# An output product in four column tiles of 32, evicted 64 partitions at a time

**Profiler page.** How to read it: one execution, slowest core, us unless ns; L and a number is a source line. 1 busy time by engine, 2 the same in 40 slices (tenths; PEclk the granted TensorE clock), 3 DMA queues, 4 the chain that set the end, 5 groups by cost and what they waited for, 6 DMA issues and landing times.

```text
span 65.4 us, 723 instructions; the slowest of 8 cores (63.4 to 65.4 us)
## 1 busy us (share of the span) xinstructions
PE 62.6 (96%) x259; PEld 48.7 (74%) x259; DVE 30.1 (46%) x61; ACT 26.4 (40%) x50; POOL 0.8 (1%) x6
## 2 busy tenths in 40 slices
PE   5999999999999999999999999999999999999970
PEld 2226787888888888888888888888888888888510
DVE  3446989979999999978000000000000055005500
ACT  5315365177693600010000444414056655763570
POOL 5000000000000000000000000000000000000000
DMA  0599999999999950000000000000000000000000
GB/s 0 145 159 193 270 319 277 338 361 308 357 279 374 330 223 0 0 0 10 0 0 0 0 0 0 0 0 0 0 0 10 0 0 0 0 0 0 0 0 1
DMA packets 1945, 6.47 MB, mean 99 GB/s; under 512 B 484, under 2 KB 742, under 8 KB 1814
## 3 DMA queue, kind: packets, MB, share of 16 engines
q1 hardware_dynamic: 1942, 6.43, 32.5%
HBM read 6.43 MB, written 0.00 MB: 98 GB/s over the span
## 4 chain that ended last, share of the span: by engine, by line
PE 96%; ACT 1%; issue 0%
PE fc_ps L186 54%; PE fc_ps L234 16%; PE even_ps L234 11%; PE odd_ps L234 5%; PE odd_ps L245 4%; PE odd_ps L252 1%; PE even_ps L249 1%; PE odd_ps L272 1%; PE fc_ps L272 1%; ACT y_row L329 1%; PE odd_ps L249 1%
## 5 line engine op out<-in xcount | busy, mean ns | idle before, releaser
L186 PE MATMUL fc_ps<-onehot,w_hi 128*128 128x512 f32 x72 | 22.8, 418 | 0.0
L186 PE MATMUL fc_ps<-onehot,w_lo 128*128 128x512 f32 x72 | 21.9, 405 | 0.0
L186 PEld LDWEIGHTS fc_ps<-onehot,w_hi 128*128 128x128 f32 x72 | 14.6, 203 | 3.6 <-DVE onehot L341 0.3
L186 PEld LDWEIGHTS fc_ps<-onehot,w_lo 128*128 128x128 f32 x72 | 14.1, 196 | 3.2
L406 DVE SCALAR_TENSOR_TENSOR presum<-even_ps,bn_scale,x 128x256 f32<-128x256 f32 x4 | 1.8, 484 | 25.7 <-PE even_ps L234 25.7
L349 DVE TENSOR_TENSOR w_lo<-w_raw,w_hi 128x512 fp32r<-128x512 f32 (+1 forms) x21 | 12.6, 606 | 1.3 <-ACT w_hi L290 0.6
L294 ACT ACTIVATE w_hi<-w_raw 128x512 fp32r<-128x512 f32 x17 | 9.7, 623 | 6.6 <-DMA w_raw<-w_t 6.6
L341 DVE TENSOR_SCALAR onehot<-even_ps,cats 128x512 fp32r<-128x512 f32 x12 | 8.9, 744 | 0.9 <-PE even_ps L249 0.9
L280 ACT ACTIVATE h<-fc_ps,bn_shift,bn_scale 128x512 f32<-128x512 f32 x4 | 3.1, 780 | 9.4 <-PE fc_ps L186 9.4
L322 ACT ACTIVATE x<-presum,bn_shift 128x256 f32<-128x256 f32 x8 | 3.8, 508 | 4.0 <-DVE presum L406 4.0
L341 DVE TENSOR_SCALAR onehot<-odd_ps,cats 128x512 fp32r<-128x512 f32 x6 | 4.5, 742 | 0.0
(11 more groups left out here) (44 smaller groups left out, 28.4 us busy)
## 6 DMA issues: line engine op xcount, KB each, us to landing
w_raw<-w_t SPq DMA_DIRECT2D x4, 768.0 KB, 12.0
dense_w<-dense_t SPq DMA_DIRECT2D x1, 1536.0 KB, 16.9
w_raw<-w_t SPq DMA_DIRECT2D x3, 256.0 KB, 5.4
w_raw<-w_t SPq DMA_DIRECT2D x1, 512.0 KB, 7.1
w_raw<-w_t SPq DMA_DIRECT2D x1, 192.0 KB, 3.7
z_rows<-z_t SPq DMA_DIRECT2D x1, 96.0 KB, 2.1
w_raw<-w_t SPq DMA_DIRECT2D x1, 64.0 KB, 2.0
vectors<-bn_vectors SPq DMA_DIRECT2D x1, 35.0 KB, 14.5
```

Source lines behind the costliest of these rows:

```text
L186: return nc.tensor.matmul(fc1_ps[m][:, :], w[:, k, cols], onehot[:, k % SLOTS, :], start=first, stop=last)
```

**Timings so far.**

| what | value |
|---|---|
| device time, median of 3 runs | 67.26 us (67.22 to 67.53) |
| profiled execution, device time | 67.46 us |
| span of the profiled core | 65.4 us (cores 63.4 to 65.4) |
| granted clock | 1.0 on every core |
| PE busy | 62.6 us (96%) |
| DVE busy | 30.1 us (46%) |
| ACT busy | 26.4 us (40%) |
| POOL busy | 0.8 us (1%) |
| HBM read | 6.43 MB |

**Reference program.**

```python
oh = one_hot(z, 48).reshape(4096, 48 * 48)
x = relu(bn(oh @ w1.T + b1))            # 512 features
x = relu(bn(x @ w2.T + b2))             # 256 features
for i in range(2):
    r = x
    h = relu(bn(x @ rw1[i].T + rb1[i]))
    h = bn(h @ rw2[i].T + rb2[i])
    x = relu(h + r)
return (x @ wout.T + bout).reshape(-1)  # one number per row
```

**Change tried.** The output product of each half becomes two products of 128 rows of the batch, one in each of two tiles of 32 columns of TensorE; over both halves four tiles fill the 128 columns. The output vector stands in the first column of a tile of 32, and the other 31 are zero, written once by GpSimd before the vector is loaded. Each result so lands in partition 0, 32, 64 or 96. One eviction handles 64 partitions by 128 elements instead of 1 by 256, with the bias broadcast to 128 partitions, and a store takes two partitions, 32 apart. The load of the output vector moves behind that of the dense weights.

```diff
+Y_BLOCKS, Y_COLS = 4, 32
+Y_BLOCK = TB // Y_BLOCKS
+Y_OF_PART = Y_BLOCKS // PARTS
...
-        wout = sb("wout", [P, M2])
-        bout_sb = sb("bout_sb", [1, 1])
+        wout = sb("wout", [P, M2, Y_COLS])
+        bout_sb = sb("bout_sb", [P, 1])
...
-        y_row = sb("y_row", [1, TB])
+        y_sb = sb("y_sb", [P, Y_BLOCK])
...
-            sp.dma_start(wout[:, :], wout_t).then_inc(wout_in, 16)
-            sp.dma_start(bout_sb[:, :], bout).then_inc(bout_in, 16)
+            sp.dma_start(bout_sb[:, :], bout.partition_broadcast(P)).then_inc(bout_in, 16)
             sp.dma_start(dense_w[:, :, :], dense_t).then_inc(dense_in, 16)
-            for n, (cols, _, _) in enumerate(parts):
+            sp.wait_ge(wout_cleared, 1)
+            with nc.allow_non_contiguous_dma(reason="one weight per partition and feature block"):
+                sp.dma_start(wout[:, :, 0:1], wout_t).then_inc(wout_in, 16)
+            for n in range(PARTS):
+                rows = slice(n * Y_OF_PART * Y_COLS, (n + 1) * Y_OF_PART * Y_COLS, Y_COLS)
 
                 sp.wait_ge(y_ready, n + 1)
-                sp.dma_start(y[:, cols], y_row[:, cols]).then_inc(y_stored, 16)
+                sp.dma_start(y[n * Y_OF_PART:(n + 1) * Y_OF_PART, :],
+                             y_sb[rows, :]).then_inc(y_stored, 16)
...
+            nc.gpsimd.memset(wout[:, :, :], 0.0).then_inc(wout_cleared, 1)
...
                     pe.wait_ge(x_ready[BLOCKS], M2 * n + m + 1)
-                    end = nc.tensor.matmul(odd[0][0:1, cols], wout[:, m:m + 1],
-                                           x[BLOCKS][:, m, cols], start=(m == 0),
-                                           stop=(m == M2 - 1))
+                    for j in range(n * Y_OF_PART, (n + 1) * Y_OF_PART):
+                        rows = slice(j * Y_COLS, (j + 1) * Y_COLS)
+                        cols = slice(j * Y_BLOCK, (j + 1) * Y_BLOCK)
+                        end = nc.tensor.matmul(odd[0][rows, :Y_BLOCK], wout[:, m, :],
+                                               x[BLOCKS][:, m, cols], start=(m == 0),
+                                               stop=(m == M2 - 1))
                 end.then_inc(y_summed, 1)
...
-            for n, (cols, _, odd) in enumerate(parts):
+            for n, (_, _, odd) in enumerate(parts):
+                rows = slice(n * Y_OF_PART * Y_COLS, (n + 1) * Y_OF_PART * Y_COLS)
 
                 act.wait_ge(y_summed, n + 1)
-                nc.scalar.activation(y_row[:, cols], odd[0][0:1, cols], ACT.Identity,
-                                     bias=bout_sb[:, 0:1]).then_inc(y_ready, 1)
+                nc.scalar.activation(y_sb[rows, :], odd[0][rows, :Y_BLOCK], ACT.Identity,
+                                     bias=bout_sb[rows, 0:1]).then_inc(y_ready, 1)
```

More of the change, by code:

```diff
@@ L45 @@
 half = TB // PARTS
+Y_BLOCKS, Y_COLS = 4, 32
+Y_BLOCK = TB // Y_BLOCKS
+Y_OF_PART = Y_BLOCKS // PARTS
+assert Y_BLOCKS * Y_COLS == P
 BN_COLS = M1 + M2 + BLOCKS * 2 * M2
@@ L116, in mlp_kernel @@
         vectors_in = sem("vectors_in")
+        wout_cleared = sem("wout_cleared")
         wout_in = sem("wout_in")
@@ L440 @@
         "wout_t": columns(get("wout").reshape(-1)),
-        "bout": get("bout").reshape(1, 1),
+        "bout": get("bout").reshape(1),
     }
@@ L450 @@
             for name, a in arrays.items()]
-    out = nc.dram_tensor("y", (1, TB), F32, kind="ExternalOutput").ap()
+    out = nc.dram_tensor("y", (Y_BLOCKS, Y_BLOCK), F32, kind="ExternalOutput").ap()
     mlp_kernel(nc, *args, out)
```

**Outcome.** Run time went up by 1.2%.

The changed kernel took 68.13 us in the median of 4 runs (67.99 to 68.22), beside 67.28 us (67.22 to 67.53) for the kernel before: a ratio of 1.0117, 95% interval 1.0086 to 1.0149. It is slower by about 0.8 us.

What follows compares the result with a forecast made beforehand. TensorE was taken as the bound, its matmuls without a gap until 63.44 us. Minus 0.13 us for the eviction and minus 0.03 us for matmuls, store unchanged, gave about 67.1 us, 8 times in 10 between 66.8 and 67.45 us.

Steps and rivals of the forecast that it cites:

- The store taken as unchanged: Last store, behind the last eviction: two pieces of 512 bytes in place of one of 1 KB, no change in time.
- The matmul term: Output product behind the last x: between minus 0.2 and plus 0.1 us, weighed at minus 0.03 us.
- the prediction's estimate of 0.11 us: Output product: one record of 128 columns, against 0.22 us that a record of 256 adds in the dense layers.
- The loads of 32 columns: Output product: weight loads might no longer hide behind so short a stream, up to plus 0.1 us.
- the strongest way to slower: Tile matmuls drain between tiles, each of the last four paying some 0.27 us; about 0.5 us net, 67.7 us; slower 0.10.
- The eviction term: Last eviction, 256 elements in one partition to 128 in 64: at 1.06 ns each, minus 0.13 of 0.465 us.

**Why the prediction was wrong.**

The kernel before took 67.28 us and the changed one 68.13 us, ratio 1.0117 (1.0086 to 1.0149). The forecast was 67.1 us with a range up to 67.45 us.

**The main cause was in no term of the sum.** The prediction took the change to act only on the last 1.9 us of TensorE's work, the evictions and the stores. The change's larger tile for the output vector moved the one-hot rows, the streamed operand of the first layer's 144 matmuls, from a multiple of 64 bytes to one of 32 only. Once at full pace, each of these matmuls then started 0.2333 us after the one ahead instead of 0.2289 us, on every core, in a layer where TensorE is the bound: 0.5 to 0.6 us. Shown both ways: 32 unused bytes ahead of these rows in the kernel before brought 0.2333 us and 68.04 us beside 67.44 us; 32 unused bytes ahead of them in the changed kernel brought 0.2289 us back, and 67.45 us beside the 67.47 us of the kernel before. The SBUF page of the Trainium skill (SBUF — State Buffer, section Operand start alignment) says that a float32 operand may start at any multiple of 4 bytes, as a matter of what is legal and not of speed. The traces agree on what is legal: kernels with these rows at 145632 and at 145824 bytes did the same work, each of the matmuls only 4.4 ns later behind the one ahead.

**The store taken as unchanged cost 0.45 us.** The prediction held two pieces of 512 bytes equal to one of 1 KB because the bytes are the same. SyncE was busy 0.49 to 0.62 us with a store of two pieces and 0.26 us with one, and from the end of the last eviction to the end of the span it took 1.96 to 2.00 us instead of 1.50 to 1.57 us. The last store lies bare on the path: nothing runs beside it. With each store cut to one row of the two, so that half of the outputs stayed unwritten, the end was 1.49 to 1.55 us again. With one partition's 256 results split in two pieces in the kernel before, it was 2.00 to 2.04 us. So it is the number of pieces. About half is the issue of the last store, 0.49 us instead of 0.26 us; the wait for it to land read 1.0 us instead of 0.8 us.

**The matmul term came out beyond its better bound.** It was given minus 0.2 us, if the tiles run side by side, to plus 0.1 us, and weighed at minus 0.03 us. From the load of the weights behind the last x to the end of TensorE's work it took 63.44 - 62.73 = 0.71 us before and 63.86 - 63.42 = 0.44 us after: minus 0.27 us. The tiles did run side by side: the 8 records of 128 columns of the first half took 0.63 us, whereas 8 in turn at the prediction's estimate of 0.11 us each, with the 0.27 us that the last takes, would be 7 x 0.11 + 0.27 = 1.04 us. The page "TensorE: Matmul & The Clock Gate" of the Trainium skill (Part 3, Packing small matmuls) says that matmuls on different tiles of the array run at the same time; the trace agrees, with 0.63 us instead of 1.04 us. The loads of 32 columns did not get in the way, and the draining between tiles that was named as the strongest way to slower did not show: the time came out slower, and for other reasons.

**The eviction term was right in kind and near in size.** Minus 0.13 us was forecast; 0.465 us became 0.363 us, minus 0.10 us, or 0.8 ns for each of the 128 elements. The forecast's 1.06 ns came from two instructions of which one reads PSUM and the other SBUF. Together, product and eviction gained 0.38 us on every core, more than forecast. That gain was real, and the store alone, with 0.45 us, more than used it up; the moved rows made most of the loss that is left.

**What was right to leave out.** The clearing on GpSimd, the broadcast bias, and the later weight load of 4-byte pieces added some 270 packets and no time that can be seen: with the rows moved back and the stores cut to one row, the kernel took 67.10 us beside 67.47 us, about the 0.38 us less that product and eviction give.

The four terms, 0.5 to 0.6, plus 0.45, minus 0.27 and minus 0.10 us, sum to 0.6 to 0.7 us; the interval of the ratio is 0.58 to 1.00 us. What the median has beyond that was not traced to a cause.

**What to carry to other kernels.**

A tile that grows moves every tile allocated behind it: work out where the operands of the longest loop start before and after. If a streamed operand has left its multiple of 64 bytes, try to move it back, for the price of a few unused bytes; that it helped is shown here for one layer and two pairs of starts. Multiply even a few ns by the number of matmuls when TensorE is the bound. Count the pieces of the last store, not its bytes, since its whole cost stands at the end; if small results come out in several partitions, what the product gains can be less than what the store loses.

**What the runs showed of the hardware that was not expected.**

- Matmuls of 512 columns on float32r rows came every 0.2289 us from a start at 145600 or 145856 bytes (multiples of 64) and every 0.2333 us from 145632 or 145824 (multiples of 32 only), on every core but one. No other offsets were tried; both fast starts lie 64 bytes behind a multiple of 128, so a start at a multiple of 128 is not shown either way. The float32 matmuls of the dense layers kept 1.73 us for 8, although their streamed tiles moved off a multiple of 64 too.
- On the slowest core of either kernel the first layer's matmuls up to about 10 us started 0.427 us apart, at a granted clock that reads 1.00 there as well: the spacing shows this early pace, the granted clock does not.
- One core of 32 had 0.2334 us with its rows at a multiple of 64, from the first matmuls at the fast pace to the end of the layer; no cause is shown.
- A store of 1 KB in two pieces took about 0.45 us more than in one, from one partition as from two, issue and landing together.
- The switch from products of the whole array to tiles of 32 columns cost nothing that can be seen: from the start of the last dense record to the first of the product it is 0.31 us in both kernels (61.23 to 61.54 us before, 61.93 to 62.24 us after).
